# Attention scores and linear-attention products issued alternately on two row groups of the array

**Trace summary.** One profiled execution on the slowest core, in us unless ns is written; L12 is line 12 of the kernel. 1 busy time (PEld: TensorE's weight loads), 2 busy tenths in 40 slices (PEclk: granted clock), 3 DMA queues, 4 the chain that ended last, 5 costly groups with the idle time before them and its releaser, 6 DMA issues.

```text
span 2556.3 us, 63068 instructions
## 1 busy us (share of the span) xinstructions
PE 2038.7 (80%) x20734; PEld 1339.0 (52%) x20734; DVE 1334.5 (52%) x4071; ACT 854.3 (33%) x1629; POOL 1503.2 (59%) x2118
## 2 busy tenths in 40 slices
PE   2479898998898898889889887889869977999300
PEld 1235555545455455445455556776645537999300
DVE  2436557656755675575565663333349981222122
ACT  1123334333433343334333343444315532333100
POOL 5544447545645564465464455556777776666676
PEclk9657679868968898797786999999979988999655
DMA  1644335343533533352342343334211112222222
GB/s 32 111 62 72 64 59 95 70 72 67 90 58 60 94 74 66 64 92 57 72 77 50 60 141 92 92 91 143 80 49 43 45 48 65 70 69 70 61 77 77
DMA packets 174346, 187.44 MB, mean 73 GB/s; under 512 B 26537, under 2 KB 152242, under 8 KB 171058
## 3 DMA queue, kind: packets, MB, share of 16 engines
q1 hardware_dynamic: 120242, 132.06, 26.2%
q0 software_dynamic: 16896, 34.64, 5.7%
q10 hardware_dynamic: 36992, 17.83, 2.3%
HBM read 110.52 MB, written 73.40 MB: 72 GB/s over the span
## 4 chain that ended last, share of the span: by engine, by line
PE 63%; POOL 14%; issue 11%; DVE 6%; DMA 3%; ACT 1%; SPq 0%; POOLq 0%; DVEq 0%; ACTq 0%
POOL big L874 8%; PE ring L794 8%; PE psA L2188 5%; PE psA L802 4%; PE psL L802 3%; PE ring L2127 3%; PE ring L2155 3%; PE psL L2199 3%; PE psL L2202 3%; POOL xs_d L629 3%; PE ring L2117 3%; PE ring L2267 3%; PE ring L2271 2%; PE ring L2147 2%; PE ring L2171 2%
## 5 line engine op out<-in xcount | busy, mean ns | idle before, releaser
L1652 ACT ACTIVATE arena<-ring 128x512 f32<-128x512 f32 (+1 forms) x512 | 290.9, 570 | 718.2 <-PE psA L2188 555.7
L1891 DVE TENSOR_REDUCE arena<-ring 128x3 f32<-128x480 f32 (+1 forms) x368 | 223.3, 607 | 354.8 <-PE ring L2155 275.6
L1552 POOL TENSOR_SCALAR_AFFINE_SELECT arena<-arena 128x256 f32<-128x256 f32 x224 | 110.0, 491 | 368.6 <-ACT arena L1652 367.4
L874 POOL DMA_INDIRECT big<-ys_d,arena x256 | 247.7, 967 | 94.8 <-issue 94.4
L794 PE MATMUL ring<-arena 128*128 128x128 f32 x1632 | 239.1, 283 | 28.3 <-DVE arena L849 13.4
L794 PEld LDWEIGHTS ring<-arena 128*128 128x128 f32 x1632 | 205.7, 193 | 55.6 <-issue 46.7
L754 POOL COPY arena<-big 128x258 f32 (+1 forms) x272 | 138.1, 508 | 154.9 <-PE ring L794 51.7
L1908 DVE TENSOR_TENSOR arena<-arena,keep 128x512 f32<-128x512 f32 x224 | 202.1, 902 | 12.1 <-ACT arena L1652 12.0
L1897 DVE TENSOR_TENSOR arena<-ring,tri 128x512 f32<-128x512 f32 x256 | 174.2, 680 | 46.7 <-PE ring L2171 46.6
L2188 PE MATMUL psA<-arena,VA 128*9 128x128 f32 x3840 | 182.1, 304 | 14.9 <-issue 14.0
L891 DVE SCALAR_TENSOR_TENSOR X<-big,wk,X 128x128 f32<-128x128 f32 x256 | 73.0, 347 | 208.6 <-DMA big<-ys_d,arena 207.4
(11 more groups left out here) (353 smaller groups left out, 4736.9 us busy)
## 6 DMA issues: line engine op xcount, KB each, us to landing
part_d<-arena SPq DMA_DIRECT2D x64, 384.0 KB, 3.1
big<-part_d SPq DMA_DIRECT2D x154, 128.0 KB
arena<-xs_d SPq DMA_DIRECT2D x272, 64.0 KB, 1.8
ys_d<-big ACTq DMA_DIRECT2D x136, 128.0 KB, 1.9
X<-part_d SPq DMA_DIRECT2D x70, 128.0 KB
big<-part_d SPq DMA_DIRECT2D x22, 384.0 KB
arena<-in_L_attn_x_dram SPq DMA_DIRECT2D x32, 256.0 KB, 11.4
big<-part_d SPq DMA_DIRECT2D x22, 256.0 KB
```

The lines of the kernel that those rows point to most:

```text
L874: nc.gpsimd.indirect_dma_start(out=dst[:, k, j, :], out_offset=None, in_=ys_d[layer][:, :], in_offset=bass.IndirectOffsetOnAxis(ap=rows[:, ...
L1652: V.activation(PB[q % 4].rearrange("p a b c -> p (a b c)")[:, 0:n], src[:, 0:n], ACT.Exp, scale=RSQ)\
L1891: V.tensor_reduce(mmax[:, j, hs[0]:hs[-1] + 1], src.rearrange("p (h u) -> p h u", u=w), AX_X, ALU.max)\
```

**Timings so far.**

| | before |
|---|---|
| profiled execution: time, span | 2558.06 us, 2556.3 us |
| busy in the span: PE, PEld, DVE, ACT, POOL | 2038.7, 1339.0, 1334.5, 854.3, 1503.2 us |
| busy from 600 to 900 us (in the attention stage): PE, DVE, ACT, POOL | 266.87, 188.58, 111.85, 164.70 of 300 us |
| mean granted TensorE clock from 600 to 900 us | 0.82 |
| chain of waits over the whole span | PE 63%, POOL 14%, issue 11%, DVE 6% |

**Computes.**

```python
# softmax attention, window of 128 over the block before and the own block
scores = jnp.einsum('bhnre,bhnse->bhnrs', qb, kc) / np.float32(np.sqrt(E))
scores = jnp.where(mask[None, None], scores, jnp.float32(-1e+30))
attn = jax.nn.softmax(scores, axis=-1)
out = jnp.einsum('bhnrs,bhnse->bhnre', attn, vc)
...
# linear attention, one chunk of 128 tokens
A = jnp.einsum('bhce,bhde->bhcd', qi, ki) * tril
num = jnp.einsum('bhce,bhef->bhcf', qi, S) + jnp.einsum('bhcd,bhdf->bhcf', A, vi)
den = jnp.einsum('bhce,bhe->bhc', qi, z) + A.sum(-1)
o = num / (den[..., None] + 1e-06)
```

**Patch.** In even steps scores and linear products are issued by one function, one score matmul and one product in turn; both banks are claimed ahead of the first of them, and the wait for the group's linear parts moves there. In odd steps the scores stay alone. In the table of turns, and in VectorE's program, the causal product of a step comes ahead of its row maximum.

```diff
@@ table of turns
                     if attends(g):
                         aturn["s", t, q] = len(aturn)
+                    if attends(g) and q % 2 == 0:
+                        dturn["a", t, q // 2] = len(dturn)
                     if max_turn(g, j, q):
                         dturn[("m",) + max_turn(g, j, q)] = len(dturn)
-                    if attends(g) and q % 2 == 0:
-                        dturn["a", t, q // 2] = len(dturn)
@@ VectorE
+                        if attends(g) and q % 2 == 0:
+                            causal(t, q // 2)
                         if max_turn(g, j, q):
                             row_max(*max_turn(g, j, q))
-                        if attends(g) and q % 2 == 0:
-                            causal(t, q // 2)
@@ TensorE
             def scores(t, q):
...
-                if j == 0 and q == 0:
-                    pe.wait_ge(S.mrow, 32 * (g + 1) + START)
...
-            def products(t, i):
+            def scores_products(t, q):
                 g, j = divmod(t, GT)
-                if j == 0 and i == 0:
+                qs, ks = QS[g % 3], KS[g % 3]
+                if j == 0 and q == 0:
+                    pe.wait_ge(S.mrow, 32 * (g + 1) + START)
                     pe.wait_ge(S.stack[1][g % 2], 144 * (g // 2 + 1) + START)
-                bank = dbank("a", t, i)
-                for k in range(4):
-                    hd = 4 * i + k
-                    m = T.matmul(bank[:, tile(k)], KS[g % 3][LR:LR + QK, hd, tile(j)], QS[g % 3][LR:LR + QK, hd, tile(j)],
-                                 start=True, stop=True)
-                m.then_inc(S.dturn, 1)
+                bank = abank("s", t, q)
+                turn = dbank("a", t, q // 2)
+                if j in (0, GT - 1):
+                    T.matmul(bank.rearrange("p (a c) -> p a c", a=4), identb[:, :], identb[:, :].unsqueeze(1).to_broadcast([P, 4, P]),
+                             start=True, stop=True)
+                for b in range(2):
+                    hd = 2 * q + b
+                    query = qs[0:QKM, hd, tile(j)]
+                    own = ks[0:QKM, hd, tile(j)]
+                    for k in range(2):
+                        lin = 2 * q + 2 * b + k
+                        if k == 0 and not first(t):
+                            before = ks[0:QKM, hd, tile(j - 1)] if j > 0 else KS[(g - 1) % 3][0:QKM, hd, tile(GT - 1)]
+                            T.matmul(bank[:, tile(2 * b)], before, query, start=True, stop=True)
+                        if k == 1:
+                            m = T.matmul(bank[:, tile(b if first(t) else 2 * b + 1)], own, query, start=True, stop=True)
+                        p = T.matmul(turn[:, tile(2 * b + k)], ks[LR:LR + QK, lin, tile(j)], qs[LR:LR + QK, lin, tile(j)],
+                                     start=True, stop=True)
+                m.then_inc(S.aturn, 1)
+                p.then_inc(S.dturn, 1)
@@ TensorE's loop over the steps
-                        if attends(g):
+                        if attends(g) and q % 2 == 0:
+                            scores_products(t, q)
+                        if attends(g) and q % 2 == 1:
                             scores(t, q)
                         if max_turn(g, j, q):
                             maxima(*max_turn(g, j, q))
-                        if attends(g) and q % 2 == 0:
-                            products(t, q // 2)
```

**Forecast.** Attention was taken as bound by a chain of waits mostly through TensorE's matmuls. Of about 100 us in slots, 65 us reach the end, less 15 us for the clock: 2574 - 50 = 2524 us, range 2470 to 2585.

**Effect.** Faster: a run takes 7.4% less time than it did.

The changed kernel takes 2361.38 us (median of four runs, 2347.19 to 2372.11) against 2567.45 us before; the ratio is 0.926 with a 95% interval of 0.915 to 0.938. That is 206 us less by the medians, 190 us by the ratio. The profiled execution took 2372.11 us, 186 us less than that of the kernel before.

The account below looks back on a forecast made before the run.

Parts of the forecast that it names:

- the chain of waits: Attention stage: the time-setting chain goes mostly through TensorE's matmuls, about a tenth in "issue", the rest in VectorE's work.
- The slots of the array: Attention stage: 256 TensorE slots for linear products, 0.32 to 0.54 us each, vanish beside the scores; 114 us at most.
- The deduction for the clock: Attention stage: TensorE will wait more for VectorE and its clock may fall; 15 us taken off the gain.
- The way to the other side: Even steps' scores wait for VectorE's bank, 0.25 us per block; without array overlap about 2615 us; slower by over 1% 0.10.

**Why the prediction was wrong.**

The forecast was 2524 us, 50 us less than before; measured were 2361.38 us, some 206 us less than the 2567.45 us beside it. The direction was right, the size a quarter.

**The main cause.** The change added 240 wait instructions to TensorE's program, and these moved the bounds of its 16 KB instruction packets away from the moments when a burst of stack loads delays a packet. With 240 idle instructions added to the kernel before, and its order of work kept, the time fell to 2415.64 us, from 2588.54 us beside it: 173 us. In the profiled executions the attention stage became 153 us shorter. TensorE's halts without any instruction, 86.7 us in that stage, fell to 1.3 us, and as its mean clock rose from 0.80 to 0.87, its matmuls took 69 us less (1244 to 1175 us busy). The other way round, 128 idle instructions at the head of the changed kernel's TensorE program brought 38.9 us of halts back, and the kernel took 2454.32 us, 93 us more (the two were not timed side by side).

**The step that failed** is the reading of the chain of waits. It had 11% of "issue", waits for nothing that the profile shows; the forecast named them and priced them at nothing, without a reason, as one of the things beside TensorE's matmuls. They were worth more than all that it priced: with them gone and the order of work kept, the kernel took 173 us less. Asked for TensorE's waits line by line, the same trace gives 17 waits of up to 11.2 us for nothing shown, one of them within a run of matmuls where no semaphore stands (from 614.08 us, 6.5 us long), and the queue that brings instructions has no packet from 602 to 617 us around that one. That was to be seen before the change. What no row showed was that this change would end it; but a range of 2470 to 2585 us took TensorE's halts as fixed, and each edit tried that added instructions to TensorE's program moved them.

**Why in step.** A packet holds 256 instructions: 105 packets came while TensorE took up 26831 (matmuls, weight loads and waits counted in the trace). All 17 halts of the kernel before begin a whole number of 256 instructions apart, most of them 4096, sixteen packets, from that two groups on. Two groups are 4081 instructions long in its program, so the bounds stray by only 15 in two groups and meet the burst in nearly every group. With 240 more, two groups are 4111 long, and the bounds stray as slowly the other way. In the two bursts looked at, the changed kernel's packet starts just ahead of the first load (532.62 us against 533.08, 614.53 against 614.55); in the kernel before the last one had started 5.8 us ahead (596.60 us against 602.38), so that the next fell into the burst. Nothing in the change aims at that.

**The slots of the array: right in kind, near in size.** The prediction held that the four products, on rows 64 to 111, would run beside the scores on rows 0 to 49 and that their slot of 0.32 us would vanish; a product starts within 0.01 us of a score, the eight matmuls take 0.33 us where four scores alone took 0.32 us, and the 0.64 us from the maxima to the attended matmuls became 0.32 us. The Trainium skill, in "TensorEngine Tiling (Array Packing)", Key Properties, says that different tiles can execute matmuls in parallel; the trace agrees. What the order of work is worth once the halts are gone was not timed side by side: against the kernel before with 240 idle instructions it is 54 us (2415.64 to 2361.38 us), the gains over the kernel before, each timed beside it, differ by 33 us (206 and 173), and the profiled attention stages by 39 us (1234 to 1195 us). The prediction had 50.

**What of the change earns this rest.** Not the alternation: with four scores and then four products the kernel took 2364.14 us. Not the turns: with the maxima ahead of the alternating block it took 2360.96 us. What both keep is that the products follow on the scores without another shape between them; scores issued in one block and products in the next still start side by side. Both also keep the two banks' claims in one place, and no run takes either of these away alone, nor the alternation and the turns together, so that the neighbourhood earns the rest is argued from the vanished slot and not shown.

**The deduction for the clock.** The prediction priced the gain of the slots at 65 us and took off 15 us because TensorE would wait more for VectorE and its clock would fall. Against the kernel before with 240 idle instructions, TensorE's busy time in the attention stage fell by 63 us (1175 to 1112 us) and its idle time rose by 24 us (59 to 83 us), while the clock rose from 0.87 to 0.88. So the added waits cost their own length and did not lower the clock; that 65 less 15 comes near 39 is in part luck. Against the kernel before as it stood, even the sign of the deduction was wrong: the halts had kept the clock down far more. From the start of one of 3.7 us it stood at 1.2 GHz for some 24 us; without them the stage's mean rose from 0.80 to 0.88.

**The way to the other side** (scores held up behind VectorE's banks, about 2615 us) did not come about: in front of the scores of even steps TensorE waited 2.6 us for VectorE in the attention stage. Most of its added waits (63.5 us for VectorE against 35.9 us) stand in front of the maxima, 16.2 us, which now come behind the products.

**What stays open.** Why a packet is late in the burst is shown only by its absence from the queue while the loads run, and by one run that spread a part of the loads: the halts fell from 86.7 to 39.7 us, yet the time only from 2571.95 to 2529.16 us, with the mean clock at 0.78. The halts had become shorter but hardly fewer, 14 where there had been 17, and with each of them the clock fell to its lower level. A packet also came through in the midst of a burst (in the changed kernel at 621.94 us), so the loads alone don't decide it. And the kernel before with its program shifted by 128 instructions varied from 2395.80 to 2493.01 us; the one trace kept of it, of the shortest execution, has 3.7 us of halts, and what the longer ones had isn't known.

**What to carry to other kernels.**

Before pricing a change by an engine's work, list the engine's waits for "issue" and look at the instruction queue around the long ones: halts in the middle of a group without semaphores, a whole number of packets apart, which end just behind a late instruction packet, are a cost that any edit can move. When a change gains far more than its mechanism can give, run the old order with the same number of idle instructions, and the new order with a shifted stream; two such runs told luck from merit here. And where two kinds of matmul can sit on different rows of the array, put them next to each other: here the slot of the second kind vanished, and alternating them by hand gained nothing more.

**What the runs showed of the hardware.**

TensorE's program is streamed in 16 KB packets (138 of them, 2.26 MB, in the kernel before), in the attention stage one for every 256 instructions that TensorE took up. In its 15 halts of 3.5 us and more the engine stopped when 383 to 524 instructions had been taken up since the start of the last packet, in ten of them 476 or more, so never much over two packets' worth. The Trainium skill, in "Runtime: NRT & Kernel Launch", Instruction fetch mechanics, says that the sequencer fetches 16 KiB blocks of 256 instructions by its own DMA queue while it executes the one before, and that the cost is mostly hidden. Packet and count agree with the trace; hidden it was not here, with 86.7 us of halts. In "Advanced Engine Details and Errata", ISA Cache, the Trainium skill gives a cache of only two lines of 16 KB, and beside it 128 KB on TensorE. The stop after two packets' worth fits the two lines, and not the 128 KB.

Matmuls on rows 64 to 111 started before scores on rows 0 to 49 that stood ahead of them in the program: the first product at 626.78 us, the second score at 626.83 us, with all four scores issued first. The Trainium skill, in "TensorE: Matmul & The Clock Gate", The mechanism, calls matmuls a strict FIFO in start and end; the start times of this trace say otherwise for matmuls on different rows.
